# First two query groups and half of the latents as plain float32 products; keys, values and the rest of the latents in three passes

**Profile.** One profiled execution on the slowest core, in us unless ns is written; L12 is line 12 of the kernel. 1 busy time (PEld: TensorE's weight loads), 2 busy tenths in 40 slices (PEclk: granted clock), 3 DMA queues, 4 the chain that ended last, 5 costly groups with the idle time before them and its releaser, 6 DMA issues.

```text
span 158.5 us, 2482 instructions; the slowest of 8 cores (158.1 to 158.6 us)
## 1 busy us (share of the span) xinstructions
PE 150.6 (95%) x826; PEld 125.8 (79%) x826; DVE 135.4 (85%) x321; ACT 114.3 (72%) x212; POOL 3.6 (2%) x12
## 2 busy tenths in 40 slices
PE   6899999999999999999999999999999999999980
PEld 6699888587686688888888888887877888888870
DVE  1886817699598999989899898998899999999864
ACT  3176484988797989888897986963765897769600
POOL 1300000000000000000000000011000000000001
PEclk9999999999999999999999999999999999999999
DMA  5999999999976655875767465091648499895001
GB/s 123 189 410 322 336 344 332 345 339 343 347 252 242 248 201 207 261 230 217 230 250 265 134 192 209 23 331 48 236 161 253 169 326 290 308 319 193 0 0 66
DMA packets 6635, 36.81 MB, mean 232 GB/s; under 512 B 864, under 2 KB 1248, under 8 KB 3040
## 3 DMA queue, kind: packets, MB, share of 16 engines
q1 hardware_dynamic: 6480, 36.54, 68.9%
q10 hardware_dynamic: 144, 0.13, 0.2%
HBM read 36.41 MB, written 0.26 MB: 231 GB/s over the span
## 4 chain that ended last, share of the span: by engine, by line
PE 84%; DVE 8%; ACT 2%; DMA 2%; issue 1%; POOL 0%; DVEq 0%; ACTq 0%
PE psQ L322 6%; PE psQ L325 6%; PE psQ L321 6%; PE psS L321 6%; PE psS L325 6%; PE psS L322 6%; PE psS L435 4%; PE psW L321 4%; PE psW L322 4%; PE psW L325 3%; PE psW L422 3%; DVE cut_lo L600 3%; PE psS L434 3%; PE psT L397 2%; DMA x_own<-x 2%; PE psX L377 2%
## 5 line engine op out<-in xcount | busy, mean ns | idle before, releaser
L600 DVE TENSOR_TENSOR cut_lo<-raw,cut_hi 128x1024 fp32r<-128x1024 f32 (+1 forms) x68 | 76.5, 1156 | 7.8 <-ACT cut_hi L844 7.6
L844 ACT ACTIVATE cut_hi<-raw 128x1024 fp32r<-128x1024 f32 (+1 forms) x68 | 65.2, 1006 | 2.5 <-DMA raw<-w_q 1.3
L901 ACT ACTIVATE probs<-probs,nmax 128x128 f32<-128x128 f32 (+1 forms) x32 | 14.2, 444 | 4.8 <-DVE nmax L663 4.7
L321 PE MATMUL psS<-cut_hi,xT_hi 128*128 128x512 f32 x40 | 16.1, 402 | 0.1
L322 PE MATMUL psS<-cut_lo,xT_hi 128*128 128x512 f32 x40 | 15.8, 394 | 0.0
L325 PE MATMUL psS<-cut_hi,xT_lo 128*128 128x512 f32 x40 | 15.5, 396 | 0.0
L321 PE MATMUL psW<-cut_hi,o_hi 128*128 128x512 f32 x32 | 13.1, 411 | 0.4 <-issue 0.4
L321 PE MATMUL psQ<-cut_hi,xT_hi 128*128 128x512 f32 x32 | 12.8, 400 | 0.0
L322 PE MATMUL psQ<-cut_lo,xT_hi 128*128 128x512 f32 x32 | 12.6, 394 | 0.0
L322 PE MATMUL psW<-cut_lo,o_hi 128*128 128x512 f32 x32 | 12.6, 394 | 0.0
L325 PE MATMUL psQ<-cut_hi,xT_lo 128*128 128x512 f32 x32 | 12.6, 394 | 0.0
(11 more groups left out here) (159 smaller groups left out, 308.4 us busy)
## 6 DMA issues: line engine op xcount, KB each, us to landing
raw<-w_gu SPq DMA_DIRECT2D x10, 1024.0 KB, 6.3
raw<-w_q SPq DMA_DIRECT2D x8, 1024.0 KB, 16.2
raw<-w_o SPq DMA_DIRECT2D x8, 1024.0 KB, 6.1
raw<-w_dn SPq DMA_DIRECT2D x10, 512.0 KB, 6.2
raw<-w_lat SPq DMA_DIRECT2D x2, 512.0 KB, 8.1
w_k_raw<-w_k SPq DMA_DIRECT2D x1, 1024.0 KB, 13.1
w_v_raw<-w_v SPq DMA_DIRECT2D x1, 1024.0 KB, 17.7
x_own<-x SPq DMA_DIRECT2D x1, 256.0 KB, 3.4
```

The lines of the kernel that those rows point to most:

```text
L321: nc.tensor.matmul(dst, hi_l, hi_r, start=start and n == 0, stop=False)
L600: nc.vector.tensor_tensor(cut_piece(cut_lo, c, q), raw_piece(c, q), fp(cut_piece(cut_hi, c, q)), ALU.subtract).then_inc(cut_done, 1)
L844: return nc.scalar.activation(dst, src, ACT.Copy)
L901: nc.scalar.activation(p, p, ACT.Exp, bias=nmax[:, i:i + 1], accum_out=rsum[:, i:i + 1]).then_inc(exp_done, 1)
```

**Timings so far.**

| what | before |
|---|---|
| time, median of 2 runs | 161.7 us (161.59 to 161.8) |
| the profiled execution: own time, span | 161.02 us, 158.5 us |
| TensorE matmul busy (PE) | 150.6 us, 95% of the span |
| TensorE weight load busy (PEld) | 125.8 us, 79% |
| VectorE busy (DVE) | 135.4 us, 85% |
| ScalarE busy (ACT) | 114.3 us, 72% |
| granted TensorE clock, 40 slices | 90% of full speed or more in every slice |
| chain that ended last | PE 84%, DVE 8%, ACT 2%, DMA 2% |
| 28 to 32 us: PE, DVE, ACT busy; DMA | 4.00, 2.83, 4.00 us of 4; 336 GB/s |
| 32 to 36 us: PE, DVE, ACT busy; DMA | 4.00, 3.96, 3.37 us of 4; 326 GB/s |
| 56 to 64 us: PE, DVE, ACT busy; DMA | 8.00, 7.93, 7.38 us of 8; 238 GB/s |

**Task.**

```python
h = layernorm(x)                                   # 256 x 512 per sequence
q = h @ Wq.T                                       # 32 heads of 128
k_lat, v_lat = h @ Wk_down.T, h @ Wv_down.T        # 8 x 32 latents each
k_cmp, v_cmp = split(interleave(k_lat, v_lat))
k, v = k_cmp @ Wk_up.T, v_cmp @ Wv_up.T            # 8 heads of 128 each
attn = softmax(causal(q @ k.T / sqrt(128))) @ v    # 4 query heads on each k/v head
x = x + layernorm(attn @ Wo.T)
x = x + layernorm(moe(layernorm(x)))               # 2 of 16 experts, and a shared one
```

**Change tried.** The first two query groups are computed from uncut weights straight in turned form, 16 plain float32 products of 128 columns each per group, so that their cuts, their copies and their turns go. The first two of the four 128-row chunks of the latent product take uncut weights and an uncut copy of the turned input; the other two stay in three passes. Keys and values take cut weights and latents that are themselves cut into two parts. The key weights are now loaded ahead of the first query group, all chunks share one ring of 7 raw buffers, and 4 matmuls instead of 11 are issued ahead of the latents to keep TensorE busy.

```diff
-RAW_SLOTS, CUT_SLOTS = 6, 5
+RAW_SLOTS, CUT_SLOTS = 7, 5
...
-    stream = [("lat", 0), ("q", 0), ("k", 0), ("q", 1), ("v", 0)]
+    stream = [("lat", 0), ("k", 0), ("q", 0), ("q", 1), ("v", 0)]
...
-BY_QUARTERS = 2
+BY_QUARTERS = 1
...
-WHOLE = ("k", "v")
-CUT = [c for c, (what, _) in enumerate(STREAM) if what not in WHOLE]
-RING_AT = {c: n for n, c in enumerate(CUT)}
-PIECES = [(c, q) for c in CUT for q in range(0, quarters(c), piece_quarters(c))]
+DIRECT = 2
+CUT = [c for c, (what, i) in enumerate(STREAM) if what != "q" or i >= DIRECT]
+CUT_AT = {c: n for n, c in enumerate(CUT)}
+PLAIN = 2
+def first_quarter(c):
+    return PLAIN if STREAM[c][0] == "lat" else 0
+PIECES = [(c, q) for c in CUT for q in range(first_quarter(c), quarters(c), piece_quarters(c))]
...
-WARM_START, WARM_FIRST, WARM_MIDDLE = 11, 11, 11
+WARM_START, WARM_FIRST, WARM_MIDDLE = 11, 4, 11
...
-        bank_x = [[psT[:, 0, 0:2 * P], psT[:, 0, 2 * P:]], [psT[:, 1, 0:2 * P], psO[:, 0:2 * P]]]
+        bank_x = [[psT[:, 0, 0:2 * P], psT[:, 0, 2 * P:]], [psT[:, 1, 0:2 * P], psQ[:, 0:2 * P]]]
         bank_lat = [psS[:, 0, :], psS[:, 1, :], psO[:], psW[:]]
+        bank_direct = [psX[:], psQ[:]]
...
+                if before == AT["lat", 0]:
+                    sp.wait_ge(*used_up(before))
...
+            def direct_queries(g):
+                c = AT["q", g]
+                pe.wait_ge(xT_own_done, 1)
+                pe.wait_ge(*landed(c, 0))
+                for h in range(HPG):
+                    for ch in range(CH):
+                        at = ch * QUARTER + h * D
+                        mm = nc.tensor.matmul(bank_direct[g][:, h * OWN:(h + 1) * OWN], raw[c % RAW_SLOTS][:, at:at + D],
+                                              xT[:, ch, 0:OWN], start=ch == 0, stop=ch == CH - 1)
+                mm.then_inc(q_mm, 1)
             def queries(g, chs=range(CH)):
-                if g:
-                    pe.wait_ge(q_sb_done, g)
+                if g > DIRECT:
+                    pe.wait_ge(q_sb_done, g - DIRECT)
...
             def latents():
-                for c, j in [(c, j) for js in ((0, 1), (2, 3)) for c in range(CH) for j in js]:
-                    if c % 2 == 0 and j == 0:
-                        pe.wait_ge(xT_lo_done, 2 + c // 2)
-                    hi, lo = weights(AT["lat", 0], slice(c * QUARTER + j * P, c * QUARTER + (j + 1) * P))
-                    mm = three(bank_lat[j][:, 0:S], hi, lo, xT_hi[:, c, :], xT_lo[:, c, :], c == 0, c == CH - 1)
-                    if c == CH - 1:
-                        mm.then_inc(lat_mm, 1)
-            def latents_ready():
-                pe.wait_ge(lat_even_done, 8)
-                pe.wait_ge(lat_odd_done, 8)
+                pe.wait_ge(xT_own_done, 1)
+                pe.wait_ge(xT_other_done, 1)
+                pe.wait_ge(*landed(AT["lat", 0], 0))
+                for c in range(PLAIN):
+                    for j in range(4):
+                        at = c * QUARTER + j * P
+                        nc.tensor.matmul(bank_lat[j][:, 0:S], raw[AT["lat", 0] % RAW_SLOTS][:, at:at + P], xT[:, c, :],
+                                         start=c == 0, stop=False)
+                pe.wait_ge(xT_lo_done, 2)
+                for j in range(4):
+                    for c in range(PLAIN, CH):
+                        hi, lo = weights(AT["lat", 0], slice(c * QUARTER + j * P, c * QUARTER + (j + 1) * P))
+                        mm = three(bank_lat[j][:, 0:S], hi, lo, xT_hi[:, c, :], xT_lo[:, c, :], False, c == CH - 1)
+                    mm.then_inc(lat_mm, 1)
             def keys(g, bank):
-                for c in range(UPC):
-                    at = c * NG * D + g * D
-                    mm = nc.tensor.matmul(bank, whole("k", slice(at, at + D)), lat[:, 0, c, :],
-                                          start=c == 0, stop=c == UPC - 1)
+                terms = [weights(AT["k", 0], slice(c * NG * D + g * D, c * NG * D + (g + 1) * D)) for c in range(UPC)]
+                for c, (hi, lo) in enumerate(terms):
+                    nc.tensor.matmul(bank, hi, lat_hi[0][:, c, :], start=c == 0, stop=False)
+                    nc.tensor.matmul(bank, lo, lat_hi[0][:, c, :], start=False, stop=False)
+                pe.wait_ge(lat_lo_done, 1)
+                for c, (hi, _) in enumerate(terms):
+                    mm = nc.tensor.matmul(bank, hi, lat_lo[0][:, c, :], start=False, stop=c == UPC - 1)
                 mm.then_inc(k_mm, 1)
...
             def early_keys(g):
-                latents_ready()
+                pe.wait_ge(lat_hi_done, 1)
...
             def values(n):
                 t, half = n % 2, n // 2
+                pe.wait_ge(lat_hi_done, 2)
+                pe.wait_ge(lat_lo_done, 2)
                 if n >= 2:
                     pe.wait_ge(v_lo_done, n)
                 for c in range(UPC):
                     at = c * NG * D + half * QUARTER
-                    mm = nc.tensor.matmul(bank_v[n], lat[:, 1, c, t * P:(t + 1) * P],
-                                          whole("v", slice(at, at + QUARTER)), start=c == 0, stop=c == UPC - 1)
+                    mm = three(bank_v[n], lat_hi[1][:, c, t * P:(t + 1) * P], lat_lo[1][:, c, t * P:(t + 1) * P],
+                               *weights(AT["v", 0], slice(at, at + QUARTER)), c == 0, c == UPC - 1)
                 mm.then_inc(v_mm, 1)
...
             turn_x(1)
             keep_warm(WARM_FIRST)
             latents()
-            queries(0)
+            direct_queries(0)
             early_keys(0)
-            turn_queries(0)
             early_keys(1)
             scores(0)
             early_keys(2)
             early_keys(3)
-            queries(1)
+            direct_queries(1)
             values(0)
             values(1)
-            turn_queries(1)
...
+            def xT_other_out():
+                dve.wait_ge(turn_mm, 2)
+                nc.vector.tensor_copy(xT[:, 0:PLAIN, P:],
+                                      bank_x[1][0].rearrange("p (c q) -> p c q", c=2)).then_inc(xT_other_done, 1)
             def xT_low():
-                low(xT_hi_done, 1, xT_lo[:, :, 0:P], psT[:, 0, :].rearrange("p (c q) -> p c q", c=CH), xT_hi[:, :, 0:P],
-                    xT_lo_done)
-            def xT_low_half(half):
-                cs = slice(2 * half, 2 * half + 2)
-                low(xT_hi_done, 2 + half, xT_lo[:, cs, P:], bank_x[1][half].rearrange("p (c q) -> p c q", c=2),
-                    xT_hi[:, cs, P:], xT_lo_done)
-            def odd_latents(j):
+                low(xT_hi_done, 1, xT_lo[:, :, 0:P], xT[:, :, 0:P], xT_hi[:, :, 0:P], xT_lo_done)
+            def xT_low_other():
...
+            def lat_low(part):
+                low(lat_hi_done, part + 1, lat_lo[part][:], lat[:, part, :, :], lat_hi[part][:], lat_lo_done)
...
+            xT_other_out()
             xT_low()
-            xT_low_half(0)
-            xT_low_half(1)
-            cut(6)
-            odd_latents(0)
-            odd_latents(1)
+            xT_low_other()
             cut(2)
-            odd_latents(2)
-            odd_latents(3)
+            latents_out(0, 1)
+            latents_out(1, 1)
+            cut(2)
+            latents_out(2, 1)
+            lat_low(0)
+            lat_low(1)
             nc.vector.tensor_scalar(x_in[0][:], x_in[0][:], mean_var[:, X0, 0:1], None,
                                     ALU.subtract).then_inc(x_centred, 1)
-            cut(2)
             dve.wait_ge(mask_landed, 16)
             row_max(0)
+            cut(2)
             normalise_probs(0)
-            cut(1)
+            cut(2)
             v_low(0)
-            cut(1)
             v_low(1)
...
+            def lat_high(part):
+                act.wait_ge(lat_act_done, 10)
+                high(lat_dve_done, 6, lat_hi[part][:], lat[:, part, :, :], lat_hi_done)
...
+                if g < DIRECT:
+                    act.wait_ge(q_mm, g + 1)
+                    turned = bank_direct[g]
+                else:
+                    act.wait_ge(qT_mm, g - DIRECT + 1)
+                    turned = psX[:]
+                copy(q_turned[:], turned.rearrange("p (h e q) -> p e h q", h=HPG, e=2)).then_inc(q_done, 1)
...
+            xT_own_out()
             xT_high()
-            xT_high_half(0)
-            xT_high_half(1)
-            cut(6)
-            even_latents(0)
-            even_latents(1)
+            xT_high_other()
             cut(2)
-            even_latents(2)
-            even_latents(3)
-            q_out(0)
+            latents_out(0, 0)
+            latents_out(1, 0)
+            cut(2)
+            latents_out(2, 0)
+            latents_out(3, 0)
+            latents_out(3, 1)
+            lat_high(0)
+            lat_high(1)
+            q_turn_out(0)
             k_out(0)
-            q_turn_out(0)
             k_out(1)
-            cut(2)
             k_out(2)
             k_out(3)
+            cut(2)
             exponentials(0)
-            q_out(1)
-            cut(1)
+            q_turn_out(1)
+            cut(2)
```

(103 more changed lines are left out.)

**Outcome.** Slower: a run takes 9.7% more time than it did.

The whole change takes 177.33 us (median of 11 runs, 176.79 to 179.74) where the kernel before, run beside it, takes 161.65 us (10 runs, 161.44 to 161.92): 1.097 times as long, 95% interval 1.095 to 1.100, 15.7 us more. The profiled execution took 176.81 us, with a span of 175.0 us on its slowest core.

A forecast was written before the change was run, and what follows sets the result against it. The prediction took TensorE to bound the kernel: 1.4 us from the earlier start plus 1.5 of less work minus 0.6 of waiting is 2.3, less 0.5 for nearly full VectorE, giving 159.9 us, range 158.1 to 162.0.

The forecast's parts named there:

- TensorE bounds the kernel: Where the change acts, TensorE is busy without a gap from the first latent product; VectorE close behind, 7.93 of 8 us.
- the pricing: TensorE's work, priced from the profile before: latents 0.6 us more, two query groups 0.4 more, keys 1.2 less, values 1.3 less.
- The eight plain latent products: First half of the latents: eight plain products cost 3.4 us instead of 24 passes at 2.9, 0.6 more.
- a query group: First two query groups: 16 plain products take 3.45 us against 2.80 plus 0.48 for the turn, 0.2 more each.
- a value block of six passes: Value products: a block goes from 1.72 us to six passes at 1.4, 1.3 less over four.
- The saving on the keys: Key products: a group becomes six passes, 0.71 us instead of 0.86, 1.2 less over eight.
- The earlier start: First latent product: uncut weights let it start near 9.45 us instead of 10.89, 1.4 us sooner.
- The wait for the first query weights: After the latents: query weights, behind the key weights, land near 16.3 us, latents end near 15.7, 0.6 us of waiting.
- the forecast 1.8: Whole kernel: net gain, from a sum of 2.3 us with 0.5 taken off because VectorE is nearly full in the groups.
- The strongest way to a slower kernel: Latents' longer path leaves TensorE waiting 3 to 4 us for keys and values, giving 163 us; no chance of its own.

**Why the prediction was wrong.**

The forecast was 159.9 us, within 158.1 to 162.0; the kernel took 177.33. The main cause is one thing that the forecast did not price: with the change, TensorE's granted clock falls from 1.0 to 0.81 at 13 to 15 us, on a pair of neighbouring cores at a time, and in the traces stays there. Counting the four pairs of the chip in each of 17 executions, it fell in 59 of 68, and every execution had at least one such pair. Cores with the lower clock had spans of 174 to 178 us, and cores that kept it 156.6 to 159.7, and the slowest core sets the time.

Step by step:

- "TensorE bounds the kernel" was right, and that is why the clock costs so much: TensorE is busy 95% of the span before and after, and its busy time grew from 150.6 to 166.7 us.
- The step that failed is the pricing: each product was taken at the duration that the profile before shows, which holds only at the clock of that profile. That the clock would stay at 90% or more, as in every slice of that profile, was taken over without a reason. In its place the runs showed 0.81, and the first query group took 4.26 us at that clock against 3.56 at the kept one. Even the kernel before doesn't always keep its clock: it lost it in 3 of 13 later executions, and then took 179.6 to 180.8 us.
- At the kept clock most prices were right. The eight plain latent products took 3.34 us (forecast 3.4), a query group 3.56 and 3.49 (3.45), and a value block of six passes about 1.4 (1.4). The saving on the keys was not: on a core that kept its clock the four early key groups took 3.13 us together against 3.26 on the same core before, where 0.6 less was forecast.
- The earlier start came as forecast: the first latent product starts 1.5 us sooner by the medians of the eight cores (1.4). The wait for the first query weights behind it was mis-sized at 0.6 us: the two cores of the profiled execution that stayed out of the fall to 0.81 waited 1.03 and 2.30 us. On the second, TensorE's clock stood at 0.50 between 17 and 21 us, right behind that wait, and the query group took 5.04 us. On the first, the turn of the probabilities started at 31.60 us, later than on any core before (30.81 to 31.41). So even with the clock kept the gain is small: such cores had a median span of 157.5 us, against 158.1 to 158.6 in the profile before, about 0.8 us instead of the forecast 1.8.
- The strongest way to a slower kernel was given as a stall on the longer path of the latents, 163 us. No such stall showed: on the slowest core TensorE's longest wait after its start was 1.2 us, for the latent weights.

What was shown of the trigger. The change makes the first half of the latent products plain float32 products of uncut weights. With that half alone added to the kernel before, 7 of 12 pairs of cores lost the clock (179.54 us), and 11 of 24 with the old order of the passes behind it (180.28 us). With that half multiplying zeros, same instructions, it was 3 of 40 (162.01 us), as in the kernel before on that chip (4 of 52). With that half made in three passes again and the rest of the change kept, it was 4 of 12, and the one execution that kept the clock throughout took 161.07 us. So the plain latent products on real numbers are the main trigger, and other parts of the change seem to add a smaller risk, which three executions are too few to size. Which part, was not tried.

The earlier start isn't needed for it: with the plain half alone and the old order of passes, the cores that fell in the profiled execution started their first latent product at 10.15 to 11.04 us, and the kernel before starts it at 10.26 to 10.89. Open is whether the earlier start adds to it in the whole change (8.49 to 9.96 us), and whether the plain form is needed for the larger part of the falls. With early float32r passes on parts of the input in place of the plain products, 12 of 20 pairs lost the clock (178.28 us), which isn't clearly more than the 4 of 12 with neither.

**What to carry to other kernels.**

A duration read from a profile holds at that profile's granted clock. For a kernel that keeps TensorE 95% busy on all cores, give "the clock drops to 0.81" its own place among the rivals, priced at about a tenth of the time, as here (9.7%). After any change to what TensorE multiplies or when it starts, look at span and clock per core before reading any other row: cores of the same run that differ by 17 us at 0.83 against 1.00 settle the cause at once. And try a part of a change beside the whole on one chip, several executions each; the plain half of the latents alone took 0.998 of the kernel before's time on one chip and 11% more than it on another.

**What the runs showed of the hardware that wasn't expected.**

- The clock fell by pairs of cores, not by dies: cores 2 and 3 at 0.826 beside cores 1 and 4 at 1.000 in one execution, and in no execution was only one core of a pair down (mean clock below 0.95). The Trainium skill, "TensorE: Matmul & The Clock Gate", Part 1, describes the limit as taking the whole die; in these runs the pair is the unit.
- Once down, the clock stayed at 0.81 to the end, some 160 us, in the traces of the whole change and of the plain half of the latents alone. On another chip, where the kernel before took 164.33 us, it came back after 7 to 17 us (from 17.4 to 32.6 us on one core, again with that half alone).
- Whether it falls depends on the operands: eight plain products with one operand zero left the count of falls where the kernel before has it (3 of 40 pairs against 4 of 52), with real numbers it was 18 of 36 over two batches. That page of the Trainium skill says in Part 1 that all-zero operands don't trip the limit; the run agrees, for these eight products.
- At 0.81 the span grew by 11% (157.8 to 175.0 us), less than the clock's ratio of 1.23 would give. The work doesn't all follow the clock alike: ten passes of 512 columns in a row took 0.263 us each instead of 0.231, 14% more, and a query group of products of 128 columns 4.26 us instead of 3.56, 20% more.
